# Products of a zero tile on TensorE: kept in the first and the last batch, left out of the six middle ones

### Which function is being tuned?

```
x = x + mixer(layernorm(x))             # in_proj 512 -> 2240, conv of 4 taps, 64 heads of 16, chunks of 64, out_proj
x = x + attention(layernorm(x), ctx)    # 16 heads of 32, causal, softmax
x = x + ffn(layernorm(x))               # rms norm, round to 8 bits, 512 -> 2048, gelu, rms norm, round, 2048 -> 512

# mixer, per chunk and head
Y_diag = einsum('bclhn,bcshn,bhcls,bcshp->bclhp', C, B, Lmat, X)
Y      = Y_diag + Y_off + D * Xh
out    = (rmsnorm(Y * silu(gate)) * norm_weight) @ out_proj.T
```

### Which lines change?

The middle figure of every entry of `FILL` becomes 0. In batches 1 to 6 no zero products of this kind are issued any more, 104 fewer in each batch; batches 0 and 7 keep theirs, and nothing else changes: no wait, no order of steps, no other instruction. (The single zero products at lines 775 and 793, which open a bank, stay.)

```diff
-    ('F', 1): (3, 21, 5),
-    ('F', 2): (15, 4, 24),
-    ('F', 3): (11, 2, 0),
+    ('F', 1): (3, 0, 5),
+    ('F', 2): (15, 0, 24),
+    ('F', 3): (11, 0, 0),
...
-    ('OT', 3): (0, 1, 0),
...
-    ('PT', 12): (0, 2, 3),
+    ('PT', 12): (0, 0, 3),
...
-    ('o', 0): (4, 9, 13),
-    ('o', 1): (2, 4, 0),
-    ('q2', 0, 0): (9, 16, 28),
-    ('q2', 0, 1): (10, 5, 0),
+    ('o', 0): (4, 0, 13),
+    ('o', 1): (2, 0, 0),
+    ('q2', 0, 0): (9, 0, 28),
+    ('q2', 0, 1): (10, 0, 0),
...
-    ('q2', 1, 1): (4, 1, 0),
+    ('q2', 1, 1): (4, 0, 0),
...
-    ('qb', 0): (8, 2, 30),
+    ('qb', 0): (8, 0, 30),
...
-    ('yT', 0): (30, 1, 1),
-    ('yT', 1): (12, 30, 3),
+    ('yT', 0): (30, 0, 1),
+    ('yT', 1): (12, 0, 3),
...
-    ('yT', 3): (22, 6, 8),
+    ('yT', 3): (22, 0, 8),
```

### Where does the old version spend its time?

The page is one execution under the profiler, slowest core; times in us unless marked ns, Lnnn a source line. Parts: engine busy times, 40 slices in busy tenths (PEclk is TensorE's granted clock), DMA queues, the critical chain, the costliest instruction groups (busy, mean ns, idle before and its releaser), DMA issues. The chain is left out here.

```text
span 1056.7 us, 20997 instructions
## 1 busy us (share of the span) xinstructions
PE 981.4 (93%) x7967; PEld 705.6 (67%) x7997; DVE 736.8 (70%) x1539; ACT 718.7 (68%) x1505; POOL 377.7 (36%) x306
## 2 busy tenths in 40 slices
PE   6997899999998999999998999999998999899857
PEld 4876487756775577666875577665876577675534
DVE  6777386876778676885868677785878666784354
ACT  2575287865888478873888468874878558874645
POOL 9265203740336303650237203660136303561010
PEclk9999999999999999999999999999999999999988
DMA  9447131120321022220313103320313002311000
GB/s 295 141 142 250 40 83 41 41 71 1 92 69 53 31 53 57 65 71 1 93 42 81 31 21 74 81 71 1 93 41 78 34 3 71 81 46 34 2 1 21
DMA packets 30820, 68.62 MB, mean 65 GB/s; under 512 B 5888, under 2 KB 10496, under 8 KB 30592
## 3 DMA queue, kind: packets, MB, share of 16 engines
q1 hardware_dynamic: 30720, 67.29, 22.8%
HBM read 62.56 MB, written 4.72 MB: 64 GB/s over the span
## 5 line engine op out<-in xcount | busy, mean ns | idle before, releaser
L769 PE MATMUL psM<-xT,winT 128*128 128x256 f32 (+1 forms) x1152 | 262.1, 381 | 4.4 <-ACT xT L1320 4.4
L1519 POOL TENSOR_TENSOR lring<-lring,tokc 128x1024 f32<-128x1024 f32 x64 | 126.5, 1976 | 371.7 <-ACT tokc L1367 231.4
L769 PEld LDWEIGHTS psM<-xT,winT 128*128 128x128 f32 (+1 forms) x1152 | 210.3, 187 | 43.6 <-issue 8.7
L1417 ACT ACTIVATE prob<-psR,nb 128x128 f32<-128x128 f32 (+1 forms) x256 | 104.3, 425 | 24.4 <-DVE nb L1278 18.3
L884 PE MATMUL psM<-woutT,gs 128*128 128x512 f32 x256 | 114.9, 602 | 1.0 <-POOL gs L1545 1.0
L421 PE MATMUL psM<-zero 128*128 128x256 bf16 x734 | 95.3, 279 | 9.8 <-POOL minus_half L1500 6.9
L1034 DVE TENSOR_TENSOR lring<-lring,gramd 128x1024 f32<-128x1024 f32 x64 | 83.7, 1320 | 14.4 <-ACT lring L1401 14.1
L421 PEld LDWEIGHTS psM<-zero 128*128 128x128 bf16 x734 | 70.5, 100 | 25.6 <-POOL minus_half L1500 6.8
L1023 DVE SCALAR_TENSOR_TENSOR xs<-psM,vec,xs 128x255 f32<-128x255 f32 (+2 forms) x192 | 82.2, 475 | 6.9 <-ACT xs L1337 4.4
L884 PEld LDWEIGHTS psM<-woutT,gs 128*128 128x128 f32 x256 | 48.5, 192 | 56.7 <-issue 54.7
L1508 POOL TENSOR_TENSOR pt<-pt,minus_half 128x1 f32<-128x1 f32 (+1 forms) x40 | 24.3, 609 | 169.6 <-DVE pt L1193 72.7
(11 more groups left out here) (185 smaller groups left out, 1980.5 us busy)
## 6 DMA issues: line engine op xcount, KB each, us to landing
lring<-cum_rows SPq DMA_DIRECT2D x128, 256.0 KB, 4.7
x_in<-in_x_dram SPq DMA_DIRECT2D x8, 512.0 KB, 7.3
winT<-in_winT_dram SPq DMA_DIRECT2D x8, 512.0 KB, 8.4
kq<-in_ctxT_dram SPq DMA_DIRECT2D x8, 512.0 KB, 4.8
cx<-in_ctx_dram SPq DMA_DIRECT2D x8, 512.0 KB, 3.9
out_dram<-ot SPq DMA_DIRECT2D x16, 256.0 KB, 2.3
hb<-in_w1T_dram SPq DMA_DIRECT2D x8, 256.0 KB, 6.8
att<-in_w1T_dram SPq DMA_DIRECT2D x8, 256.0 KB, 5.8
```

The costliest lines, as they stand in the source:

```text
L769: ins = pe.matmul(ps[0:n, T * j:T * j + T], winT[:, k, c0:c0 + n], xT[:, k, :], start=(k == 0), stop=(k == KH - 1))
L1417: i = a_.activation(prob[:, h % 2, P * t:P * t + P * (t + 1)], ps[:, P * t:P * t + P * (t + 1)], ACT.Exp, bias=nb[:, h, t:t + 1], scale=1. ...
L1519: g_.tensor_tensor(t, t, tokc[:, a, HG * g:HG * g + HG].unsqueeze(2).to_broadcast([P, HG, CH]), ALU.subtract).then_inc(diff_ready.sem, 1)
```

### How fast was the old version?

| | us |
|---|---|
| median of 3 runs | 1054.63 (1053.6 to 1056.89) |
| the profiled execution's own time | 1058.66 |
| its span in the trace | 1056.7 |

### What happened to the run time?

Slower: a run takes 0.80% more time than it did.

The changed kernel takes 1064.44 us, median of 4 runs (1061.22 to 1064.88), against 1054.54 us for the kernel before beside it; the ratio is 1.0080, 95% interval 1.0065 to 1.0095. So it is slower by 0.8%, 8.4 us by the ratio (the two medians lie 9.9 us apart). Two single executions far above all others are in no ratio, one of the kernel before (2793.86 us) and one of the last control (1261.92 us); the latter is the one that was profiled, so no rows of that control are shown.

A forecast was written before the change was run, and what follows sets the result against it. The prediction took a chain between ScalarE, VectorE and GpSimd, not TensorE, to set the pace where the change acts. Its sum was 1054.6 - 1.8 (small blocks) + 6 (low clock) = 1058.8 us, range 1052.5 to 1069.

The forecast's parts named there:

- TensorE does not set the pace where the zero products stand: Middle batches: TensorE runs ahead of a ScalarE, VectorE and GpSimd chain; of 72 us removed almost none is on the path.
- The clock falls in every middle batch: Around 446 to 455 us of a middle batch, TensorE idles and its clock falls to mostly 1.2 GHz for about 3 us.
- A low clock costs 1 us a batch on the path: Middle batches: slowed work costs TensorE 1.5 to 3 us, mostly absorbed before 463.39; 1 us a batch, 6 us in all.
- 0.3 us a batch come back at the small blocks where TensorE is full: Block of four at 492.20, 0.60 us before products also waiting for ScalarE: removal gives 0.3 us a batch, 1.8 in all.
- The strongest way to the other side: Clock holds or falls harmlessly; earlier diagonal products pull the mixer's end forward 0.8 us a batch: 1050 us; over 0.3% faster: 0.16.

The follow-up runs named there:

- the last control: Kernel before, all zero products kept, with 8 of 16 products of the first token half's second feed-forward product left out in batches 1 to 6: ratio 1.0016.

### Why was the prediction right, and which of its terms missed?

**Main cause.** The changed kernel is slower by 0.8%, 8.4 us, because without zero products TensorE's clock falls to 1.2 GHz over the transposes of the requantised tile q and the second feed-forward product of each middle batch, behind a wait of 5.47 us. With only the 46 zero products ahead of that place put back (30 and 16 a batch), the ratio to the kernel before is 1.0006 (0.9994 to 1.0018). With all of them left out but that one product cut by half, it is 1.0021 at the same low clock, against 1.0016 for the same cut with all zero products in place. The product grows from about 3.6 to 5.57 us, the transposes and states of the next groups queue behind it in TensorE's fixed order, and the diagonal products of group 3 begin 0.9 us after their masked matrices are ready. VectorE, and with it the rest of the batch, is later by about 1.2 us in a batch that the fall hits in full. From the transposes of q to the step behind the diagonal products, the six middle batches of the profiled execution take 5.0 us more than before; that execution is 3.2 us faster than the median.

**TensorE does not set the pace where the zero products stand, and taking 72 us of them away gives almost nothing.** Right. The zero products filled time in which TensorE would otherwise have waited. With the long blocks only moved behind the real products, so that these ran as early as without them, the ratio was 1.0018: being early gained nothing, since a chain of ScalarE, VectorE and GpSimd steps ends later anyway.

**The clock falls in every middle batch, for about 3 us.** Right in kind and too small in size. The fall comes in all six, but twice in each, and longer. In the batch at 440 us the granted clock was 0.78 in 20 us and 0.88 in the next 20, together 13.6 us at 1.2 GHz (2 x 0.22 x 20 + 2 x 0.12 x 20). Over the whole kernel it is 60 us more than before. The Trainium skill, in "TensorE: Matmul & The Clock Gate", section "HAM oscillation — how this bites in real kernels", describes the same pattern: a wait between groups of products throttles the array, and the next group starts slow, every time round. The trace agrees, twice a batch: in this one the low clock follows waits of 3.01 and 5.47 us.

**A low clock costs 1 us a batch on the path, 6 us in all.** The term that was mis-sized, and the sum with it: 1058.8 us forecast, 1064.4 measured, inside the range of 1052.5 to 1069. The measured loss is 8.4 us, 1.4 us a batch. The reasoning that most of a fall is absorbed in room left for TensorE was right for the first fall: with only the block of 21 ahead of it put back the ratio was still 1.0063, and with the other two blocks back and this fall left in place nothing was lost, though the first feed-forward product took 5.09 us instead of 3.40 (15 of 16 records in both). It was wrong for the second. There the room was counted up to the moment when the masked matrices are ready, but the product, a group of transposes and a group of states must all pass before it. In the kernel before TensorE did these without a pause and began the diagonal products at 463.53, when the masked matrices had been ready since 463.39. Its only room was in the small zero products among these steps, 14 ahead of the product and 2 behind it. How much that is shows where they are left out and the clock is held by the other 46: TensorE then waits 0.85 us for the matrices. There it needs 5.26 us from the first transposes of q to those of group 2; at the low clock it needs 7.62, and 2.36 us more do not fit into that room. The forecast had 3 us of low clock a batch and a third of it paid; measured are 10 us more a batch and a seventh of it paid. These two sizes were off against each other, and that the sum came as near as it did is partly luck.

The same section of that page of the Trainium skill puts the price of a slow stretch at half its length. By that the 60 us would be 30 us of wall time, as an estimate. Here 8.4 us were paid, because TensorE was idle or early in most of the rest; TensorE's own work does take nearly twice as long (6.47 us for a first feed-forward product that takes 3.62 at the full clock), and what of it reaches the end is read from the waits.

**0.3 us a batch come back at the small blocks where TensorE is full.** Wrong. The block of four ahead of the second feed-forward product of the other token half was taken as half on the path, but it stood wholly inside a wait. With it that product still waits for ScalarE's copy of q2T (0.34 us in the row, about 0.2 of which is the product's missing first record), without it 0.75 us:

```profile
492.20 0.60 PE L421 MATMUL psR<-zero 128*128 128x256 bf16 x4
493.13 3.40 PE L980 MATMUL psR<-w2T,q2T 128*128 128x512 bf16 x15 [0.34 <-ACT q2T L1459]
```

```profile
497.59 3.61 PE L979 MATMUL psR<-w2T,q2T 128*128 128x512 bf16 x16 [0.75 <-ACT q2T L1458]
```

The first two rows are of the kernel before, the last of the changed kernel. From the first transposes of q (at 491.18 and 495.77 us) to the product's end it is 5.35 us before and 5.43 after. From the transposes of qb behind the second fall to the first ones of the next batch it is 93.03 us before and 93.15 after. So 1.8 us were forecast for something that gives nothing. With the three long blocks back and only the 37 small products left out, the ratio was 1.0022, not under 1.

**The strongest way to the other side, 1050 us if the clock holds and products that run earlier pull the rest forward.** It did not come. Even with the clock held in five of six batches and the products of group 1 early, the kernel was not faster than before.

What stays open: why the clock still fell in one or two middle batches with three blocks in place or with the blocks moved. Which of the two later blocks, 30 or 16, holds it was not tried alone. How the loss divides between the slower transposes of q and the slower product was not separated either. And why the rest of a batch takes 0.1 to 0.3 us longer in the changed kernel, where the clock is full for most of it, is not known.

### What carries over to other kernels?

Before work that only keeps TensorE busy is taken out, ask of each gap that it leaves what TensorE does in the few microseconds behind it, and whether something waits for that: the price of a slow clock is set by the first long product behind the gap and by the room that the steps queued after it have. Of two falls in one batch of this kernel the second cost nearly everything here and the first little or nothing, and 46 of 104 products carried the whole effect. The mean clock tells that there is a loss to look for, not how large it is: at 0.958 one kernel lost 0.05% against its control, which is within the noise, and at 0.961 another lost 0.8%.

### What did the runs show of the hardware beside that?

- Zero products of bf16 whose results nobody reads kept the granted clock at 2.4 GHz behind a wait that is 5.47 us without them: 46 of them, 115 ns each, and the clock is 1.00 in 456 to 464 us. The place within the wait mattered little: 40 of them behind the real products held it too, except in batch 1.
- The first fall is not always of the same length: 0.63 and 0.52 in two windows of 4 us in the changed kernel, 0.65 and 0.93 where only the later blocks were back. Nor does the second fall cost the same in each: the second feed-forward product of batches 1 to 5 takes 5.16, 5.57, 4.46, 5.53 and 4.55 us in the changed kernel, and the periods of the batches go with it (121.1, 122.5, 120.7, 121.7 and 120.5 us), though the program is the same in each.
